# Moving and thinning zero matmuls and reordering transfers in a four-layer image kernel

### What is the reference?

```python
x = x + _L0(_gn(x))   # attention, 8 heads of 12 channels, over 1024 pixels
x = x + _L1(_gn(x))   # the same, with k and v from a sampled image
x = x + _L2(_gn(x))   # a two-way recurrence over the pixels, and a 3x3 convolution
x = x + _L3(_gn(x))   # depthwise convolutions 13x13 and 3x3

# attention, for each head, in _L0 and _L1:
attn = jax.nn.softmax(jnp.einsum('bhnd,bhmd->bhnm', q, k) * scale, axis=-1)
out = jnp.einsum('bhnm,bhmd->bhnd', attn, v)

# sampling in _L1: two convolutions of q give an offset per pixel and group
offsets = jnp.tanh(off) * OFF_SCALE
ys, xs = by[None] + offsets[:, 0], bx[None] + offsets[:, 1]
kv = jax.vmap(_bilinear)(xg, ys, xs)   # bilinear reads of the image at (ys, xs)
```

### What does the change do?

Four things are changed. In `sync`, the exchange of pair h + 1 is issued behind the shift of head h, and only that of pair 0 ahead of all shifts. In `sample`, the products of tile 0 are put ahead of the last column matmul; the second half of the q split on VectorE is put ahead of the last spread of positions; the zeros that stood behind a tile's two pairs, for tiles 1 to 6, stand between its two pairs, for tiles 2 to 7. In `WARM_NORM`, the zeros behind the small matmul go from 8 to 4 at the first norm and from 8 to 6 at the third.

```diff
         def sync(sp):
             do("sync first", sp)
-            for pair in range(PAIRS):
+
+            def exchange(pair):
+
                 for t in range(2):
                     sp.wait_ge(stack_out[t], outs(pair))
                     for to, of in ((0, HEAD_ROWS), (HEAD_ROWS, 0)):
                         sp.dma_start(swapped[t][to:to + HEAD_ROWS, pair, :].bitcast(F32),
                                      stacks[t][of:of + HEAD_ROWS, pair, :].bitcast(F32)).then_inc(swap_in[pair], DMA_INC)
+
+            exchange(0)
             for k in range(STEPS):
                 if turn_of_step(k) is None:
                     continue
...
                 if shifts_of(h) == 2:
                     sp.dma_start(low_rows(0, h)[PRODUCT_ROWS:ALL_ROWS].bitcast(F32), shift[h % 2][:].bitcast(F32)).then_inc(shift_in[h % 2], DMA_INC)
+                if h + 1 < PAIRS:
+                    exchange(h + 1)
             do("sync", sp)
...
-            for i, run in enumerate(X_RUNS):
+            def columns(i):
+
                 pe.wait_ge(S["diag_done"], i + 1)
                 if i >= 2:
                     pe.wait_ge(S["wx_link"], i - 1)
-                pe.matmul(xs_of(i), const["blocks"], diag[:].rearrange("p y x -> p (y x)")[:, run],
+                pe.matmul(xs_of(i), const["blocks"], diag[:].rearrange("p y x -> p (y x)")[:, X_RUNS[i]],
                           start=True, stop=True).then_inc(S["xs_done"], 1)
+
+            columns(0)
+            columns(1)
...
             for t in range(CHUNKS):
                 pe.wait_ge(S["wx_done"], sum(run.start <= t * P for run in X_RUNS))
+                if t == 1:
+                    columns(2)
                 for two in range(2):
                     n = t * 2 + two
                     if n >= 2:
...
                     ins.then_inc(S["sampled"], 1)
+                    if two == 0 and t > 1:
+                        if t == 2:
+                            pe.wait_ge(S["wx_link"], 2)
+                        for _ in range(WARM_SAMPLES):
+                            pe.matmul(front[:, 1, 0:WARM_COLS], warm[:, 0:P], warm[:, 0:WARM_COLS], start=True, stop=True)
                 if t >= 2:
                     turn_samples(t - 2)
                 if t == CHUNKS - 1:
                     k_run(0)
-                if 1 <= t < CHUNKS - 1:
-                    if t == 1:
-                        pe.wait_ge(S["wx_link"], 2)
-                    for _ in range(WARM_SAMPLES):
-                        pe.matmul(front[:, 1, 0:WARM_COLS], warm[:, 0:P], warm[:, 0:WARM_COLS], start=True, stop=True)
...
             spread(1)
+            q.rest(dve, 1)
             spread(2)
-            q.rest(dve, 1)
...
-WARM_NORM = ((9, 8), (7, 8), (4, 8), (4, 8))
+WARM_NORM = ((9, 4), (7, 8), (4, 6), (4, 8))
```

### What did one profiled run look like?

One profiled execution on the slowest core, in us unless ns is written; L12 is line 12 of the kernel. 1 busy time (PEld: TensorE's weight loads), 2 busy tenths in 40 slices (PEclk: granted clock), 3 DMA queues, 4 the chain that ended last, 5 costly groups with the idle time before them and its releaser, 6 DMA issues. The chain is left out here.

```text
span 380.5 us, 7238 instructions; the slowest of 8 cores (376.4 to 380.5 us)
## 1 busy us (share of the span) xinstructions
PE 343.2 (90%) x2936; PEld 157.9 (42%) x2936; DVE 299.4 (79%) x551; ACT 206.2 (54%) x255; POOL 44.2 (12%) x80
## 2 busy tenths in 40 slices
PE   6999899999989798799999999999988799998993
PEld 2456433333333343365554333333323233335692
DVE  3578899999993457777678999999931599998882
ACT  2344677677768423602444777778776359650420
POOL 6970000000000000063000000000000400000000
PEclk9999999999999999989999999999999699999998
DMA  7199000000001010000592000000000899960001
GB/s 182 38 220 223 1 3 3 1 3 3 2 3 50 0 43 2 1 2 1 143 239 62 3 1 3 3 0 3 3 3 2 81 123 124 124 45 1 2 5 43
DMA packets 42825, 17.05 MB, mean 45 GB/s; under 512 B 38344, under 2 KB 40040, under 8 KB 42792
## 3 DMA queue, kind: packets, MB, share of 16 engines
q1 hardware_dynamic: 42456, 16.32, 26.7%
q10 hardware_dynamic: 336, 0.27, 0.2%
HBM read 6.96 MB, written 0.68 MB: 20 GB/s over the span
## 5 line engine op out<-in xcount | busy, mean ns | idle before, releaser
L482 DVE TENSOR_REDUCE l_maxima<-l_banks 128x1 f32<-128x512 f32 x256 | 161.9, 679 | 12.2 <-PE l_banks L315 10.6
L457 ACT ACTIVATE l_probs<-l_scores 128x1024 f32<-128x1024 f32 x128 | 127.3, 1027 | 43.0 <-PE l_scores L339 43.0
L351 PE MATMUL l_banks<-l_probs,v_ext_sb 128*32 128x256 f32 x1024 | 81.4, 391 | 0.6 <-ACT l_weighed L451 0.3
L339 PE MATMUL l_scores<-q_swapped_sb,k_swapped_sb 64*128 64x512 f32 x138 | 54.1, 454 | 2.9 <-DMA q_swapped_sb<-l_shift 1.6
L315 PE MATMUL l_banks<-k_stack_sb,q_stack_sb 64*128 64x512 f32 x128 | 50.4, 456 | 0.7 <-DVE k_stack_sb L476 0.7
L315 PE MATMUL l_banks<-k_swapped_sb,q_swapped_sb 64*128 64x512 f32 x128 | 50.0, 455 | 0.2
L339 PE MATMUL l_scores<-q_stack_sb,k_stack_sb 64*128 64x512 f32 x118 | 47.4, 458 | 2.4 <-ACT l_probs L457 1.5
L351 PEld LDWEIGHTS l_banks<-l_probs,v_ext_sb 128*32 128x32 f32 x1024 | 20.4, 108 | 42.3 <-ACT l_probs L457 24.0
L339 PEld LDWEIGHTS l_scores<-q_swapped_sb,k_swapped_sb 64*128 64x128 f32 x138 | 21.7, 184 | 29.2 <-issue 20.9
L339 PEld LDWEIGHTS l_scores<-q_stack_sb,k_stack_sb 64*128 64x128 f32 x118 | 18.6, 184 | 30.3 <-issue 15.7
L569 POOL TENSOR_TENSOR two_heads_sb<-l_turned,l_inv 128x96 f32<-128x96 f32 x16 | 5.6, 348 | 213.7 <-DVE l_inv L515 213.7
(11 more groups left out here) (269 smaller groups left out, 453.0 us busy)
## 6 DMA issues: line engine op xcount, KB each, us to landing
toeplitz_sb<-taps_rows SPq DMA_DIRECT2D x4, 1152.0 KB, 21.4
q_swapped_sb<-q_stack_sb SPq DMA_DIRECT2D x16, 256.0 KB, 5.3
k_swapped_sb<-k_stack_sb SPq DMA_DIRECT2D x16, 256.0 KB, 5.8
w_conv_sb<-conv SPq DMA_DIRECT2D x1, 432.0 KB, 6.8
x_quads_sb<-xhat_sb SPq DMA_DIRECT2D x4, 96.0 KB
out<-x_sb SPq DMA_DIRECT2D x2, 192.0 KB, 2.2
w_sb<-w SPq DMA_DIRECT2D x2, 144.0 KB, 5.5
proj_sb<-proj SPq DMA_DIRECT2D x16, 18.0 KB
```

What stands on the lines that cost most here:

```text
L339: ins = pe.matmul(scores[u % 2][:, i, :], rows(1, h)[:, c * P:(c + 1) * P], rows(0, h)[:, half(i)], start=True, stop=True)
L351: ins = pe.matmul(pv[32 * j:32 * j + 32, 0:QUARTER], v_ext[:, c, h, :], probs[:, u % PROBS, j * QUARTER:(j + 1) * QUARTER], start=(c == 0) ...
L457: act.activation(probs[:, u % PROBS, :], scores[u % 2][:].rearrange("p i n -> p (i n)"), ACT.Exp).then_inc(S["exp_done"], 1)
L482: ins = dve.tensor_reduce(maxima[:, h % 2, c, i:i + 1], ring[r % RING][:], AX.X, ALU.max)
```

### How long did it take before?

| | |
|---|---|
| time, median of 3 | 383.01 us (382.55 to 384.28) |
| time of the profiled execution | 382.32 us |
| its span, slowest core | 380.5 us (the eight: 376.4 to 380.5) |
| mean granted TensorE clock of a core | 0.982 to 0.991 |
| TensorE matmuls busy | 343.2 us (90%) |
| VectorE busy | 299.4 us (79%) |
| ScalarE busy | 206.2 us (54%) |
| sampling, 158 to 166 us: granted clock, VectorE busy | 0.82, 4.97 of 8.00 us |
| sampling, 166 to 176 us: granted clock, VectorE busy | 0.97, 8.09 of 10.00 us |
| start of the first attention, 22 to 40 us: DMA share | 0.89 |

### Faster or slower?

Run time went up by 3.0%.

The changed kernel took 392.82 us (median of 6, 391.75 to 396.78) against 382.64 us for the kernel before (median of 6, 381.99 to 384.28). The two medians stand at 1.0266; over the three executions of 391.99, 393.65 and 396.78 us alone the ratio is 1.0298, with a 95% interval of 1.0258 to 1.0338.

What follows compares the result with a forecast made beforehand. The prediction named no single bounding engine but took all gains to be on the path, each moving everything behind it: 1.0 + 0.4 + 1.4 + 0.5 + 0.9 + 1.0 = 5.2 us, giving 377.8 us, range 374.8 to 381.2.

Steps and rivals of the forecast that it cites:

- the term for the zeros that now stand between the two pairs of products of a tile: Sampling stage: zeros between the pairs no longer delay a tile's first pair, 0.9 us for two odd tiles late in the stage.
- The drop of the clock: Sampling stage: VectorE's 2.16 us hole before tile 3, with granted clock 0.82, disappears; chance one half, counted 1.0 us.
- The strongest way to slower: Fewer zeros: clock rises later at first norm, sampling drop lasts longer, 3 to 4 us each, near 385.5 us; slower 0.05.
- The first norm: First norm: four zeros less ahead of the products in TensorE's queue let the first product start earlier, 1.0 us.
- The third norm: Third norm: zeros end after the image is ready, so two zeros less are worth about 0.4 us.
- The shifts: TensorE's two waits for a shift, 1.6 us in all, shrink with only one exchange ahead of the first shift: 1.4 us.
- The first tile ahead of the last columns: Sampling stage: products of tile 0 no longer stand behind the last two column matmuls, 0.5 us.

### Why was the prediction wrong?

The prediction was 377.8 us and faster; the kernel took 392.8 and is slower by some 3%.

- **The step that failed** is the term for the zeros that now stand between the two pairs of products of a tile. It counted what the first pair gains by no longer standing behind them, 0.9 us, and put their price in the new place at nothing, without a reason. The two pairs use different rows of the array and had run side by side, eight products in 0.77 us. A matmul on the whole array between them ends that: 0.75 us for each pair. The Trainium skill says, in the page "TensorEngine Tiling (Array Packing)", section "Key Properties", that tiles work in parallel and that a change of the tiling mode drains the engine. The trace agrees: parted, four products take the time of eight. A tile takes 2.63 us instead of 2.06 on average, and VectorE, which weighs the products, waits for TensorE. A single zero matmul of 16 columns between the pairs gives the same 2.63 us. The weighing of the eight tiles grew from 14.7 to 17.5 us on cores at the full clock: 2.8 us lost instead of 0.9 won.
- **The drop of the clock** in this stage was given a chance of one half to vanish, worth 1.0. It stayed about as frequent in the two profiles (two of eight cores each), and became long. In the kernel before the clock came back within 7 us; now it stays at the lower level, 0.50, to the end of the loop, 26 us on the core looked at, where a tile takes 4.80 us and the weighing 28.4. That is 10.9 us more than on a core of the same kernel whose clock stays up. Over six executions 18 of 48 cores took 387.7 to 394.9 us and the others 381.4 at most, and each execution had at least two such long cores: the median of the slowest core is that of a caught one.
- **The main cause of the outcome** is that the zeros part the pairs, by both ways: of the 13.7 us by which the weighing grew on the core looked at (14.7 to 28.4), 2.8 come at the full clock and 10.9 with the low one. With only the zeros moved, the kernel before goes from 382.6 to 395.6 us; with only them put back, the changed kernel takes 378.2 us and none of 32 cores is long. In 27 executions of the kernel before no core took more than 383.2 us.
- **The strongest way to slower** had been named as too few zeros: the clock rises later at the first norm and the drop in this stage lasts longer, 3 to 4 us each. The stage was right, size and reason were not: the loop has as many zeros as before, and a caught core loses 10.9 us. Taking the zeros of the loop away altogether gives 379.7 us, while eight instead of three between the pairs still left long cores at 397 to 400 us.
- **The first norm**, four zeros less, counted as 1.0: from the reciprocal of the deviation to the first product it takes 1.5 to 2.1 us now and took 1.9 to 3.7 before, by core; the mean of the eight goes from 2.9 to 1.9. In the profiles of four other variants with four zeros this mean is 2.1 to 2.5, and 2.6 in one other with eight, so about 0.5 is shown over all of them, half of what was counted. The term was read on a core whose zeros ran at the lower clock; on three of the eight cores before, the product followed the image within 0.05 us, and there was nothing to win.
- **The third norm**, two zeros less, counted as 0.4: the first product starts 7.0 to 7.1 us after the last update of the image begins, where it was 7.0 to 7.8. That is given back, since the twenty products of that line take 15.8 to 17.0 us now and took 15.7 to 16.9: the mean of the eight cores from the update to the last of them goes from 23.5 to 23.3 us, and is 23.3 to 23.7 in four other variants with six zeros. Right in kind, but no gain is shown at the end of the stage.
- **The shifts**, counted as 1.4: TensorE's waits for the first copy of a head's shift went from 1.6 us on the slowest core (1.2 to 2.6 by core) to none on any core; with the second copy, from 2.5 to 0.5 us on the slowest core of each profile. From the first product to the first scores the mean of the eight cores goes from 26.7 to 26.0 us, and from the last weighing to the end of the second attention from 120.0 to 118.8 (the six cores of each profile that weighed without a drop), 1.9 in all, though these stretches hold more than the waits. Right, if anything too small.
- **The first tile ahead of the last columns**, counted as 0.5: from the first column matmul to the first weighing it takes 3.5 instead of 3.9 us. Right.

Without the moved zeros the rest is worth 4.4 us (378.2 against 382.6, and 1.3 to 7.0 by the interval of the ratio), where these four terms had been given 3.3. In the profile of that kernel no core's clock drops in the sampling stage, while the drop had lengthened the weighing by 1.6 and 2.7 us on two cores before; this belongs to the 4.4 as well.

What stays open is why the clock does not come back while the pairs are parted, and why it falls on one core and not on another that runs the same instructions. With more zeros between the pairs fewer cores fell (5 of 48), with none and the pairs together the one core that fell in the profile came back, and on the long core of the changed kernel the clock rose between 186 and 188 us, 2 to 4 us after the last pair had ended (183.9), among turning and projecting matmuls on all rows. No run tells which property of the mix holds it down. A filler on the products' own rows, which might leave the pairs together, was not run.

### What carries over to other kernels?

Before a filler matmul is put into a gap, look at what runs side by side across that gap: products on different rows of the array may share their time, and one matmul on the whole array between them can end that: here one of 16 columns was enough to make two pairs take twice the time of one. A gap that looks like a wait for another engine is free only if the instruction behind it would not have overlapped the one before it. And on several cores, a state that catches a core in a third of its executions (18 of 48 here) sets nearly every time, so look at all cores' spans and clocks, not at one trace.

### What was not expected of the hardware?

- TensorE's records fill every microsecond from 160 to 186 (10.00 of 10.00 us), and the granted clock stays at 0.50 all that time. The Trainium skill, page "TensorE: Matmul & The Clock Gate", section "What's actually happening", calls the throttled state the default, from which activity releases the engine. Here records that fill the time, as the profile models them, did not release it.
- Zeros are not always a help to the clock, and their place counted for more than their number: with three of them between the pairs, as the only change, 23 of 48 cores took 391.0 us and more and the others 382.6 at most, and the two long cores of its profile stayed at 0.50 to the end of the loop; three behind the pairs left none of 32 long, and no zeros at all cost one core 2.5 us of weighing in its profile.
